# Flamingo block on one core: slots 0 to 7 by expert, half of the weight splits behind attention, the key mask by TensorE

**Trace summary.** How to read it: one execution, slowest core, us unless ns; L and a number is a source line. 1 busy time by engine, 2 the same in 40 slices (tenths; PEclk the granted TensorE clock), 3 DMA queues, 4 the chain that set the end, 5 groups by cost and what they waited for, 6 DMA issues and landing times.

```text
span 311.6 us, 7956 instructions
## 1 busy us (share of the span) xinstructions
PE 281.6 (90%) x2800; PEld 244.0 (78%) x2800; DVE 229.2 (74%) x535; ACT 187.5 (60%) x447; POOL 131.1 (42%) x152
## 2 busy tenths in 40 slices
PE   8688598899999999999758899999999999999990
PEld 3556476788888998877434889999999999999980
DVE  1469647899999999986794877777777777777630
ACT  2066557999998899899601554554645545556420
POOL 3004205556877876789524022332423424323121
PEclk9699689999999999999897999999999999999997
DMA  6956042345564057640003002011111110111000
GB/s 183 319 190 219 3 151 84 123 132 194 171 211 157 17 161 234 226 150 17 20 0 84 2 19 53 25 58 36 53 47 36 43 54 29 45 44 53 15 2 0
DMA packets 20196, 28.51 MB, mean 91 GB/s; under 512 B 2733, under 2 KB 16815, under 8 KB 20160
## 3 DMA queue, kind: packets, MB, share of 16 engines
q1 hardware_dynamic: 17104, 22.10, 22.0%
q0 software_dynamic: 2240, 5.12, 5.8%
q10 hardware_dynamic: 816, 0.79, 0.8%
HBM read 23.80 MB, written 5.11 MB: 93 GB/s over the span
## 4 chain that ended last, share of the span: by engine, by line
PE 54%; POOL 12%; DVE 12%; ACT 9%; issue 6%; DMA 3%; SPq 1%; POOLq 0%; DVEq 0%; ACTq 0%
PE ps L1286 6%; PE ps L1288 6%; PE ps L1287 6%; PE ps L1259 6%; PE ps L1260 6%; PE ps L1262 6%; POOL weights_odd L505 4%; POOL weights_even L505 3%; PE ps L1049 2%; DMA mcol_i<-mask_col 2%; PE ps L1115 2%; POOL stage L497 2%; PE ps L1238 2%; DMA x_rows<-x_now 1%; PE ps L1125 1%
## 5 line engine op out<-in xcount | busy, mean ns | idle before, releaser
L685 ACT ACTIVATE w_qo<-ps,stage 128x128 f32<-128x128 f32 x184 | 52.3, 372 | 16.2 <-PE ps L1262 16.2
L542 POOL DMA_INDIRECT out<-weights_even,idx_out x23 | 23.4, 1016 | 91.3 <-DVE weights_even L1016 91.3
L1259 PE MATMUL ps<-xt_pair,weights_even 128*128 128x128 f16 x184 | 40.3, 219 | 1.2 <-DVE xt_pair L992 1.2
L1260 PE MATMUL ps<-xt_pair,weights_even 128*128 128x128 f16 x184 | 40.3, 219 | 0.0
L1259 PE MATMUL ps<-xt_pair,weights_odd 128*128 128x128 f16 x184 | 40.3, 219 | 0.0
L1260 PE MATMUL ps<-xt_pair,weights_odd 128*128 128x128 f16 x184 | 40.3, 219 | 0.0
L1262 PE MATMUL ps<-xt_pair,weights_even 128*128 128x128 f16 x184 | 40.3, 219 | 0.0
L1262 PE MATMUL ps<-xt_pair,weights_odd 128*128 128x128 f16 x184 | 40.3, 219 | 0.0
L973 DVE CAST work_a<-w_qo 128x512 f16<-128x512 f32 x46 | 19.7, 427 | 24.6 <-DVE stats L981 14.7
L975 DVE TENSOR_TENSOR work_c<-w_qo,work_a 128x512 f16<-128x512 f32 x46 | 32.3, 702 | 1.6
L505 POOL TENSOR_TENSOR weights_even<-weights_odd,weights_even 128x256 f16<-128x256 f32 x32 | 22.5, 734 | 23.4 <-ACT weights_even L607 23.4
(11 more groups left out here) (187 smaller groups left out, 795.9 us busy)
## 6 DMA issues: line engine op xcount, KB each, us to landing
weights_odd<-w SPq DMA_DIRECT2D x16, 512.0 KB, 4.3
weights_even<-w SPq DMA_DIRECT2D x16, 512.0 KB, 4.4
x_rows<-x_now SPq DMA_DIRECT2D x16, 128.0 KB, 1.7
stage<-x SPq DMA_DIRECT2D x3, 512.0 KB, 7.6
stage<-x SPq DMA_DIRECT2D x2, 256.0 KB, 6.5
stage<-x_rows,idx_in POOLq DMA_INDIRECT x23, 3.1
out<-weights_even,idx_out POOLq DMA_INDIRECT x23, 2.5
work_a<-ctx ACTq DMA_DIRECT2D x1, 256.0 KB, 2.7
```

What stands on the lines that cost most here:

```text
L542: pool.indirect_dma_start(out, bass.IndirectOffsetOnAxis(ap=idx_out[:, a:a + 1], axis=0), y_rows[:, :], None, bounds_check=last_row, oob_i ...
L685: ins = nc.scalar.activation(h_full[:, cols], ps_h[1 - odd][:, cols], ACT.Relu, bias=b1_slots[:, f, bass.ds(a + 1, 1)])
L1259: pe.matmul(o, w_hi, x_hi[:, c, :], start=(c == 0), stop=False)
L1260: pe.matmul(o, w_hi, x_lo[:, c, :], start=False, stop=False)
```

**Old kernel.**

| measure | value |
|---|---|
| median of 3 runs | 311.83 us (311.77 to 311.94) |
| profiled execution, device time | 313.67 us |
| its span | 311.6 us |
| mean granted TensorE clock | 0.96 |
| busy: PE, PEld, DVE, ACT, POOL | 281.6, 244.0, 229.2, 187.5, 131.1 us |
| HBM read, written | 23.80 MB, 5.11 MB |

**Computes.**

```python
x = x + tanh(g_xattn) * xattn(layernorm(x), ctx, mask)   # x (4,512,256), ctx (4,64,256), 16 heads of 16
#   q = x @ WQ + bQ; k, v from ctx; masked softmax over 64 keys; out @ WO + bO
x = x + tanh(g_ffn) * moe(layernorm(x))                  # 2048 tokens, 8 experts, 256 -> 1024 -> 256
#   probs = softmax(x @ w_gate + b_gate); each token takes its best expert only
#   y = relu(x @ W1[e] + b1[e]) @ W2[e] + b2[e], times that probability
```

**Change tried.** Slots 0 to 7 now hold the first 128 tokens of experts 0 to 7, and only what is beyond goes to slots 8 to 22; so the first eight slots read weights at fixed addresses. In the attention loop only chunks 0 to 7 (experts 0 to 3) are split, one for every two tiles; the other eight are split in 16 pieces (one ScalarE pass and one VectorE pass each), four behind the ranking and twelve in the expert loop's first steps. The mask is spread over partitions by a matmul of ones with a diagonal, in place of a broadcast DMA. The keys are made in two halves, the second behind the first scores. The constant matmuls behind the prologue are gone, and the statistics of tiles 4 to 7 come one step earlier.

```diff
 NONE = N
 EPS = 1e-5
-SPLIT_AT = (3, 10)
+SPLIT_AT = (2, 10)
 POOL_CUTS = 4
 AHEAD = 4
 PSC = 4096.0
 WSC = 16.0
 CHUNKS = 2 * E
+EARLY = CHUNKS // 2
+LATE = {-1: (4, 5), 0: (6, 7), 1: (8, 9), 2: (10,), 3: (11, 12), 4: (13, 14), 5: (15,)}
 PLACE = 4 * F
 MAGIC = 12582912.0
...
                     sp.dma_start(b12_f[q * QUAD:q * QUAD + E, :], b12[:, n * BCH:(n + 1) * BCH]
                                  ).then_inc(b12_loaded, 16)
-            sp.dma_start(c32_sb[:, :], c32).then_inc(ctx_loaded, 16)
-            sp.dma_start(mrow_i[:, :], mask_row.partition_broadcast(P)).then_inc(mrow_loaded, 16)
             sp.dma_start(mcol_i[:, :], mask_col).then_inc(mcol_loaded, 16)
+            sp.dma_start(c32_sb[:, :], c32).then_inc(c32_loaded, 16)
             sp.dma_start(x_sb[:, 0:2, :], x[0:2 * P, :].rearrange("(t p) d -> p t d", p=P)).then_inc(x_first, 16)
             sp.dma_start(bcol_sb[:, :], bias_cols).then_inc(bcol_loaded, 16)
             sp.dma_start(wv_sb, wv.rearrange("(c p) d -> p c d", p=P)).then_inc(wv_loaded, 16)
...
             for t in range(TILES):
                 if t + 2 < TILES:
                     add_bias(t + 2)
-                split_low(t, t % 2)
+                if t % 2 == 0:
+                    split_low(t // 2, t // 2 % 2)
                 for n in range(2):
                     if t in range(SPLIT_AT[n], SPLIT_AT[n] + 6):
-                        pool.wait_ge(w1_lo_made, t + 1)
+                        pool.wait_ge(xb_ready, min(t + 3, TILES))
+                        pool.wait_ge(w1_lo_made, t // 2 + 1)
                         split_biases(n, t - SPLIT_AT[n])
                         pool.wait_ge(b12_step, 6 * n + t - SPLIT_AT[n] + 1)
-            pool.wait_ge(w1_lo_made, CHUNKS)
+            pool.wait_ge(w1_lo_made, EARLY)
...
                 act.wait_ge(w1_scaled, t + 1)
                 wait_past(act, w1_lo_made, t)
                 nc.scalar.activation(w_part(t, odd, 0), w_raw(t, odd, 0), ACT.Copy).then_inc(w1_hi_made, 1)
+            def split_w2_high(t, odd):
                 wait_past(act, w2_lo_made, t)
                 act.wait_ge(w2_loaded, (t + 1) * 16)
                 nc.scalar.activation(w_part(t, odd, 2), w_raw(t, odd, 1), ACT.Copy, scale=WSC
                                      ).then_inc(w2_hi_made, 1)
+            def late_high(n):
+                t, layer = EARLY + n // 2, n % 2
+                act.wait_ge([w1_loaded, w2_loaded][layer], (t + 1) * 16)
+                if n < 2:
+                    act.wait_ge([w1_lo_made, w2_lo_made][layer], EARLY)
+                else:
+                    act.wait_ge(low_late[layer], n // 2)
+                nc.scalar.activation(w_part(t, t % 2, 2 * layer), w_raw(t, t % 2, layer), ACT.Copy, scale=WSC
+                                     ).then_inc(high_late[layer], 1)
             def step(i, odd):
...
                     deviations(3, slice(TPB, TILES))
                     load_exp()
                 if tile(i - 1):
-                    split_high(i - 1, 1 - odd)
+                    t = (i - 1) // 2
+                    if i % 2:
+                        split_w1_high(t, t % 2)
+                    else:
+                        split_w2_high(t, t % 2)
...
                     nc.scalar.activation(r_t[:, :], r_t[:, :], ACT.Sqrt).then_inc(std2_ready, 1)
             pipeline1(step, before)
+            late_high(0)
             act.wait_ge(lshift_ready, 1)
             nc.scalar.activation(r_b[:, :, :], r_b[:, :, :], ACT.Exp).then_inc(lexp_ready, 1)
             load_sqrt()
+            for n in range(1, 4):
+                late_high(n)
             act.wait_ge(slots_ready, 3)
             def step3(a, odd):
+                if a in LATE:
+                    for n in LATE[a]:
+                        if n != 5:
+                            late_high(n)
                 if slot(a + 2):
...
                 if slot(a + 3):
                     act.wait_ge(var3, a + 4)
                     nc.scalar.activation(std3[:, :], std3[:, :], ACT.Sqrt).then_inc(std3_ready, 1)
...
                 dve.wait_ge(s, steps[s])
             nc.vector.memset(warm, 0.0).then_inc(warm_zeroed, 1)
+            nc.vector.memset(ones, 1.0).then_inc(ones_ready, 1)
             nc.vector.memset(onehot[:, TILES, :], 0.0).then_inc(prep, 1)
             steps[prep] += 1
-            dve.wait_ge(mrow_loaded, 16)
-            link(prep, nc.vector.tensor_scalar(mrow[:, :, :].rearrange("p b k -> p (b k)"), mrow_i[:, :],
-                                               0.0, None, ALU.not_equal))
-            link(prep, nc.vector.tensor_reduce(n_keys[:, :], mrow[:, :, :], AX.X, ALU.add))
-            link(prep, nc.vector.reciprocal(inv_keys[:, :], n_keys[:, :]))
-            link(prep, nc.vector.tensor_scalar(masked[:, :, :], mrow[:, :, :], -1.0, 1.0, ALU.mult, ALU.add))
             dve.wait_ge(mcol_loaded, 16)
             nc.vector.tensor_scalar(mcol[:, :], mcol_i[:, :], 0.0, None, ALU.not_equal
                                     ).then_inc(mcol_ready, 1)
             dve.wait_ge(mcol_ready, 1)
-            dve.wait_ge(ctx_loaded, 32)
-            link(prep, nc.vector.tensor_tensor(share[:, :], mcol[:, :], inv_keys[:, :], ALU.mult))
-            link(prep, nc.vector.tensor_tensor(share[:, :], share[:, :], c32_sb[:, C_HALF:C_HALF + B], ALU.mult))
-            link(prep, nc.vector.tensor_tensor(
-                diagonal, mrow[:, :, :].rearrange("p b k -> p (b k)").rearrange("p (r n) -> p r n", r=2),
-                ident.unsqueeze(1).to_broadcast([P, 2, P]), ALU.mult))
-            link(prep, nc.vector.tensor_tensor(
-                mixer[:, :, :].rearrange("p r n -> p (r n)").rearrange("p (b k) -> p b k", b=B), masked[:, :, :],
-                share[:, :].unsqueeze(2).to_broadcast([P, B, KEYS]), ALU.mult))
+            dve.wait_ge(c32_loaded, 16)
+            def by_key(v):
+                return v.rearrange("p (r i) -> p r i", r=2).unsqueeze(3).to_broadcast([P, 2, 2, KEYS])
+            nc.vector.tensor_tensor(
+                diagonal.rearrange("p r (i k) -> p r i k", i=2), by_key(mcol[:, :]),
+                ident.rearrange("p (i k) -> p i k", i=2).unsqueeze(1).to_broadcast([P, 2, 2, KEYS]), ALU.mult
+            ).then_inc(diagonal_ready, 1)
+            link(prep, nc.vector.tensor_tensor(own[:, :], mcol[:, :], c32_sb[:, C_HALF:C_HALF + B], ALU.mult))
+            dve.wait_ge(diagonal_ready, 1)
+            dve.wait_ge(mask_spread, 1)
+            mask = ps_pv[:, 0:D].rearrange("p (b k) -> p b k", b=B)
+            link(prep, nc.vector.tensor_reduce(n_keys[:, :], mask, AX.X, ALU.add))
+            link(prep, nc.vector.reciprocal(inv_keys[:, :], n_keys[:, :]))
+            link(prep, nc.vector.tensor_tensor(share[:, :], own[:, :], inv_keys[:, :], ALU.mult))
+            link(prep, nc.vector.scalar_tensor_tensor(
+                mixer[:, :, :].rearrange("p r n -> p (r n)").rearrange("p (b k) -> p b k", b=B), mask, 0.0,
+                share[:, :].unsqueeze(2).to_broadcast([P, B, KEYS]), ALU.is_equal, ALU.mult))
             nc.vector.tensor_tensor(mixer[:, :, :], mixer[:, :, :], diagonal, ALU.add).then_inc(mixer_ready, 1)
...
                     s = ps_scores.rearrange("p (h k) -> p h k", k=KEYS)
                     nc.vector.tensor_reduce(row_max[:, :], s, AX.X, ALU.max).then_inc(max_made, 1)
                     dve.wait_ge(max_made, i + 2)
+                    if i == -1:
+                        dve.wait_ge(k_made, 2)
                     wait_past(dve, exp_made, i + 1)
                     nc.vector.tensor_tensor(shifted[:, :].rearrange("p (h k) -> p h k", k=KEYS), s,
                                             row_max[:, :].unsqueeze(2).to_broadcast([P, HEADS, KEYS]),
                                             ALU.subtract).then_inc(shift_made, 1)
-                if tile(i - 2) and not (isinstance(i, int) and i == TILES + 1):
-                    split_w2_low(i - 2, odd)
+                if 0 <= i - 3 < TILES - 2 and i % 2:
+                    t = (i - 3) // 2
+                    split_w2_low(t, t % 2)
                 if tile(i - 1):
                     dve.wait_ge(out_made, i)
                     dve.wait_ge(xb_ready, i)
...
                     nc.vector.tensor_scalar(xc[:, :], x1_now[:, :], mv[:, 0:1],
                                             None, ALU.subtract).then_inc(xc_ready, 1)
                     nc.vector.tensor_copy(var2[:, bass.ds(i - 1, 1)], mv[:, 1:2]).then_inc(var_kept, 1)
+                if i == -1:
+                    statistics(range(TPB, 2 * TPB), x_loaded[1])
                 if i == 0:
-                    for n in range(1, B):
+                    for n in range(2, B):
                         last = statistics(range(n * TPB, (n + 1) * TPB), x_loaded[n])
                     link(prep, last)
...
             nc.vector.tensor_tensor(r_b[:, :, :], r_b[:, :, :], by_tile(r_t[:, :]), ALU.mult
                                     ).then_inc(lshift_ready, 1)
+            split_w2_low(EARLY - 1, 1)
```

(109 more changed lines are left out.)

**Forecast.** With half of the chunks left for later, PE alone was taken to bound the attention loop. The terms -5 -3 -1.5 +2.3 -1.3 +3 +0.5 summed to about -5 us: 307 us, range 302 to 311.5.

**After the run.** Change in run time: +2.6%.

| measure | before | after |
|---|---|---|
| median | 311.88 us (311.77 to 312.66) | 319.64 us (318.80 to 322.59) |
| ratio to before, 95% interval | | 1.026 [1.019, 1.033] |
| span of the profiled execution | 311.6 us | 317.0 us |
| mean granted TensorE clock | 0.96 | 0.93 |
| busy: PE, DVE, ACT, POOL | 281.6, 229.2, 187.5, 131.1 us | 267.7, 232.6, 181.4, 102.4 us |

The kernel is slower. The same marks in both traces say where. Each row is the difference of two start times, in us; the first block of rows of x1 and of y are the VectorE instructions that write them.

The account below looks back on a forecast made before the run.

Parts of the forecast that it names:

- Attention loop: Attention tiles: with half of the chunks split later, PE alone bounds the loop; 0.35 us a tile over 14 tiles, -5 us.
- -1.5 us at its end: End of the attention loop: ten constant matmuls twice removed and shorter ACT steps give -1.5 us.
- Prologue: Before attention: earlier mask column -2 us, halved keys -1.9 us, less about 1 us for the TensorE mask: -3 us.
- Router: Between attention and experts: two low splits before the ranks and three small route operations add +2.3 us.
- gather to first expert matmul: Before the first expert matmul: 26 constant matmuls (5.71 us) go, two more DVE splits take back part: -1.3 us.
- The clock: First expert work: without constant matmuls the clock drops to 1.2 GHz, and that work starts at it: +3 us.
- The expert loop: Expert stage: twelve splits make DVE late for some slots, mostly inside the one-slot slack: +0.5 us.
- My rival for "slower": Attention gains nothing, clock low through two slots (+5 us), DVE's lateness reaches PE (+3 us): 314 us; slower 0.09.

**Why the prediction was wrong.**

The forecast was 307 us, faster with a chance of 0.86; the kernel took 319.64 us, 2.6% slower (1.019 to 1.033). What decided it is the order of the late splits on ScalarE and VectorE in the first expert slots, where both engines wait for each other in a ring; with that order alone changed the kernel took 310.1 us. Step by step, with start times from the two profiled executions. (A late piece of a split is a high pass on ScalarE and then a low pass on VectorE. The hidden activations are ScalarE's pass over the result of layer one. An x1 block and a y block are the VectorE instructions that write 128 rows of the attention's and of the experts' output.)

- **Attention loop** ("0.35 us a tile, -5 us", and -1.5 us at its end): right in the sum and in the steady part, wrong at the end. Where ScalarE's three split passes filled every step, steps of 5.66 and 7.65 us now alternate, 6.65 us on average where it was 6.94. The stretch became 6.11 us shorter, forecast 6.5. But ten steady steps gave 3.2 of it, the first three, which the forecast didn't treat apart, gave 3.6 (22.62 us in place of 26.24), and the last two, where 1.5 us were to be won, became 0.7 us longer (11.22 us in place of 10.55). That the sum fits is in part luck. With all splits back in attention the first three steps took 26.23 us again.
- **Prologue** ("-3 us"): right in mechanism, too small. It gave 6.65 us, or 5.1 to 7.6 us by the five other traces with the same prologue, where the first x1 block stands at 33.6 to 36.0 us. The mask column is in use at 2.62 us, and the first half of the keys takes 1.13 us where the whole took 3.75, which is less than half: the clock was 0.52 between 10 and 16 us before and 1.00 between 9 and 14 us after, and only the halving had been counted.
- **Router** ("+2.3 us") and **gather to first expert matmul** ("-1.3 us"): right, +2.45 and -1.29 us. Up to here the kernel was 11.6 us ahead.
- **The clock** ("+3 us" for the first expert work): it did fall, to 1.2 GHz from 134 us until about 162 us, but it isn't the main cause. With the constant matmuls put back alone the mean clock rose from 0.93 to 0.95 and the time was 319.06 us (ratio to before 1.016, which leaves room for up to some 3 us); with only the order of ScalarE's passes changed the mean clock stayed at 0.93 and the time fell to 310.1 us. In a kernel with no late splits and no constant matmuls the end of attention took 4.5 us and the start of the experts 1.9 us longer than before, the first at a clock of 0.50 and the second from a start at 0.50; that the clock cost them is argued from the traces and was not tried. How much of the forecast 3 us the changed kernel lost to it stays open.
- **The expert loop** ("twelve splits make VectorE late for some slots, mostly inside the one-slot slack: +0.5 us"): this step failed, and it decides the sign. The first y block came 4.79 us later behind the first expert matmul, and the blocks from first to last took 12.20 us longer. What it had wrong is the wait: it set VectorE's added busy time against the slack of a slot, and had no term for ScalarE's late passes, which wait for VectorE.

The main cause is a ring of waits between ScalarE and VectorE in the first expert slots. In the traces both engines take their instructions in the order of the program. VectorE had its late low passes at the end of a step; ScalarE had its late high passes at the start of the next, each waiting for the low pass that last read the place it overwrites, and the hidden activations stood behind them; VectorE's step waits for those activations. The loop of two low passes, one high pass after the last of them, the hidden activations and VectorE's own work took 8.9 us where a slot of TensorE's work takes 5.64, though VectorE was busy only 6.3 us of it and ScalarE 4.9. Steps in which ScalarE had to wait for one low pass took 7.78 us, whether VectorE made one or two. TensorE stood idle for 9.1 us in these slots. Nothing but the order had to be changed to show it: with ScalarE's late passes behind the hidden activations the kernel took 310.1 us (ratio to before 0.989, 0.983 to 0.994), and the steps of 8.9 us became 6.74. That takes back 8.6 of the 12.2 us. Of the other 3.6 us, 2.1 are TensorE's remaining idle time (three waits of 0.21, 0.91 and 0.94 us), and they go with VectorE's work as such: in steps of 6.74 us it is busy for 6.3 us, and 6.74 is more than 5.64. Four such steps make VectorE 4.4 us late, so the slack that I counted on absorbs about half of it. 1.1 us are only a shift of the first mark (the first y block stands 0.04 us behind its matmuls in place of 1.16), and 0.4 us aren't placed. With all splits back in attention and the rest of the change kept, the slots took 5.64 us again and the kernel 311.0 us, beside 320.99 us for the changed kernel on the same chip; so neither the fixed slots nor anything else that was kept slows the expert loop.

Of the 4.8 us ahead of the first y block the ring's order gives nothing back (17.13 us with the order changed, 17.00 in the changed kernel), and the constant matmuls hardly anything (16.86 us). With the late pieces out the stretch took 14.15 us, so they cost 2.9 us of it: the trace has TensorE waiting 2.68 us for the gates, behind two of VectorE's low passes, where it had waited 0.41 us. The other 1.9 us remain without late pieces. A run that moves only those passes behind the gates was not made.

My rival for "slower" had the right place in part: it charged the clock with 5 us and VectorE's load in the first slots with 3 us. The load is about that size (2.1 us of TensorE's idle time, or 3.6 by the y blocks). But it expected no gain in attention, gave 5 us to a clock that isn't the main cause, and never asked what ScalarE's late passes wait for, the 8.6 us that decide. The sum added busy times against a slot's length; it would have had to follow each new wait in both queues.

The Trainium skill, Perfetto Trace Analysis, "Identifying Performance Opportunities", puts the engine with the highest occupancy first, and then asks which semaphore the gaps of that engine wait on. Here the first advice alone doesn't lead to the cause: in an 8.92 us step TensorE's matmul records fill 83%, its weight loads 77%, VectorE is at 71% and ScalarE at 55%. The second does, once it is applied to the least busy of these too: the 2.27 us gap on ScalarE ahead of its high pass names VectorE's low pass. The same section says that a gap which repeats over a stretch can mean that there isn't enough memory for the next tile; the trace agrees in kind, as each high pass waits until a place of raw weights has been read.

The Trainium skill, TensorE: Matmul & The Clock Gate, "The HAM clock gate", says that idle time brings TensorE to 1.2 GHz and that activity brings it back. The trace of the changed kernel agrees with the first (0.50 between 140 and 154 us, where TensorE is busy 2.75 of 14 us). The second did not show at once: in the run with all splits in attention there are 8 us in which TensorE's records, whose ends are modelled, leave no idle time and the clock stayed at 0.50.

**What to carry to other kernels.**

When work is moved into a pipelined loop, draw for both engines where in the order of its program each piece stands and which wait stands in front of the work that others need: a piece that waits for the end of the other engine's step must not stand ahead of what that engine's next step needs. An idle share on every engine is no proof of slack, since a ring can be longer than any engine's work; that steps with unlike loads have the same length is a sign of one. Distances between the blocks that one engine writes are not the bottleneck's loss, either: look at what TensorE waits for. A lower mean clock may be the consequence of a wait rather than the cause of the time, and two runs tell which: one with the warm-keeping work put back alone, one with the wait taken away alone.

**What the runs showed of the hardware that was not expected.**

- In the run with all splits in attention, one wait of 1.44 us on TensorE near the end of the loop was followed by the 1.2 GHz level, and the clock did not come back in the 8 us from 132 to 140 us although TensorE recorded no idle time there (ends of matmuls are modelled); the last two steps took 15.07 us in place of 10.55.
- In the prologue the clock was 1.00 between 9 and 14 us, where the kernel before had 0.52 between 10 and 16 us. Whether the earlier mask, the matmuls that spread it or the constant matmuls between them did that was not tried.
